# Layer 3's loads made in layer 2's last units, its first heads split by tokens, and both score halves of a quad together

## The chip, the cores and the metric

One core of a Trainium2 chip runs the whole kernel. The metric is the device time of one execution in microseconds, the median of several runs.

## The reference

Three layers follow one another on 4 sequences of 1024 tokens with 256 channels, all in float32. Each ends with a residual sum and a layer norm. Layer 1 is causal attention with a batch norm on its projections, layer 2 is cross attention with 8 heads of 128 to one context of 616 tokens, and layer 3 is causal self attention with rotary positions, 16 heads of 16, followed by a mixture of 8 experts of which 2 are taken. The change touches the end of layer 2 and the attention of layer 3, which is this:

```python
q_in = _apply_rope(xh, sin, cos).reshape(B, S, E)
k_in = q_in
v_in = x
...
q = (q_in @ Wq.T + bq).reshape(B, S, H, D)
k = (k_in @ Wk.T + bk).reshape(B, S, H, D)
v = (v_in @ Wv.T + bv).reshape(B, S, H, D)
scores = jnp.einsum('bqhd,bkhd->bhqk', q, k) * scale
scores = jnp.where(causal[None, None], scores, jnp.asarray(-jnp.inf, dtype=scores.dtype))
attn = jax.nn.softmax(scores, axis=-1)
ctx = jnp.einsum('bhqk,bkhd->bqhd', attn, v).reshape(B, S, E)
attn_out = ctx @ out_proj_w.T + out_proj_b
x1 = _layer_norm(x + attn_out, ln1_w, ln1_b)
```

## The kernel before

`build` calls layer 1, layer 2, layer 3's attention and the experts in order. Each works in blocks; a block ends when all five engines are through, and its semaphores are cleared in a block of their own. Within a block each engine runs its own instructions in the order written, and semaphores tie the engines together. Products that need full precision are made from a high part and a low part of each operand (`mm3`, L81 to L83: three matmuls): ScalarE writes the high part, VectorE subtracts it from the full value for the low part.

**Layer 2** (`layer2`) goes through 8 chunks of 512 tokens with 8 heads each, 64 units; `tensor_order2` writes TensorE's order by hand. The heads' outputs go round a ring of 12 tiles, `outT`; of the last two chunks' heads chunk 6 has tiles 0 to 7 and chunk 7 tiles 8 to 11 and 0 to 3. At the end of a chunk four output projections (`project_out`, L926) follow, VectorE adds the residual (`residual`, L1055 and on), GpSimd takes the root, VectorE normalises, and SP stores the chunk (L827). In the last chunk nothing is left to overlap these four.

**Layer 3's start.** `load_layer3` is a block of its own: SP issues 20 loads (L1257, L1258, L1273), ScalarE and VectorE split the weights (`split`, L1116 and L1122), GpSimd fills `V` and the three `ks` tiles with ones (L1281, L1283), TensorE multiplies the value bias through the output weights (L1292). The next block begins with VectorE's rotation of both chunks of 512 tokens (`first_rotation`, L1757 to L1764: cosine product, two sine products, sum). TensorE transposes the rotated tokens (L1490), projects queries and keys (`project_qk`, four tiles of 128 rows by two chunks), ScalarE and VectorE evict with the bias (L1655, L1775).

**Heads.** A phase handles 4 heads of one sequence; there are 16 phases. `load_heads` (L1419) on SP copies a phase's rows into `qs` and `ks`, 24 copies each: per head three of queries and three of keys, since the high and low parts are stacked so that one matmul of 48 rows makes all three products.

**Fills and scores.** A softmax needs the row maxima. For these the scores are computed first with the queries in rows, 20 "fills" per phase (`fill`, L1520, masks L1530), into a ring of three PSUM banks, two banks a fill. VectorE takes the maxima (L1784). `transpose_maxima` (L1543) turns them, ScalarE writes their negative (L1663), and SP copies it as a 49th row into `qs` (L1426). Then the scores are computed again with keys in rows (`scores`, L1555, masks L1561), so that the exponential (L1680) needs no further shift. A quad is one block of 128 keys for one chunk of 512 queries and all 4 heads; it has two score halves of two heads each, with a PSUM tile for each half. The weighted sum (`weighted`, L1575) takes a quad with both halves; the one of a quad stands behind the score halves of the next.

**The order of layer 3** is written by `attention_order3`. Per phase it walks over 12 quads; fills of the next phase and side work (rotation, transposes of x, values, projections, output) are spread over the quads by cost. In a quad's turn come the next quad's first half, some of the side work, the next quad's second half, the weighted sum of this quad, and more side work. When a chunk of queries is done ScalarE copies the sums out (`raw_copy`, L1670), just ahead of the exponential of a second half. Every engine takes its instructions of layer 3 in this one order. The first phase is different: its fills stand ahead of all its quads, with the values and the last projections among them.

## Time and profile before

| | us |
|---|---|
| median of 3 runs | 2266.65 (2265.77 to 2270.15) |
| the profiled execution | 2275.92 |
| its span, first to last instruction | 2274.1 |
| TensorE busy | 1984.8 (87%) |
| VectorE busy | 1424.8 (63%) |
| ScalarE busy | 1181.0 (52%) |
| GpSimd busy | 349.1 (15%) |
| TensorE's mean granted clock | 0.926 of 2.4 GHz |

The profile is one execution on the chip. PE is TensorE, DVE VectorE, ACT ScalarE, POOL GpSimd, SPq and ACTq the queues on which SP and ScalarE issue DMAs. Times count from the span's start. A timeline row gives start, duration, engine, line, operation, output and inputs with shapes and a count; brackets at its end give the idle time before it and who ended that. The ends of matmuls are modelled, so neighbouring ones overlap in the rows; distances between starts are the better measure.

### The profile page before, as it was taken

How to read it: one execution, taken by the hardware profiler on the slowest of the kernel's cores; microseconds unless marked ns; L12 is line 12 of the kernel's file. 1: busy time of each engine (PE TensorE's matmuls, PEld its weight loads, DVE VectorE, ACT ScalarE, POOL GpSimd, SP SyncE). 2: the span in 40 equal slices, each digit the busy share in tenths (PEclk: the TensorE clock that was granted, in tenths of full speed). 3: DMA queues.
4: the chain of work that ended last, by engine and by line, in shares of the span. 5: the costliest groups of instructions: out<-in, count | busy, mean ns of one | idle time of the engine just before them, and what ended most of it. 6: DMA issues, size and time to landing. Idle time of an engine off the chain costs nothing. (4 is left out here: it accounts for less than half of the span.)

```text
span 2274.1 us, 36337 instructions
## 1 busy us (share of the span) xinstructions
PE 1984.8 (87%) x13220; PEld 1479.6 (65%) x13220; DVE 1424.8 (63%) x3108; ACT 1181.0 (52%) x2121; POOL 349.1 (15%) x450
## 2 busy tenths in 40 slices
PE   8899868999999999999935888888888988739996
PEld 6788737888888888888823444444444443426775
DVE  1577646767677676776634566666666666327776
ACT  0344426868777786777611455555555545412231
POOL 0222200000000000000022012122030020114455
PEclk9899979999999999999966899999989888859998
DMA  4102030000000000000023213122221221040110
GB/s 144 56 22 72 20 113 10 10 1 19 15 6 19 1 20 1 10 10 1 10 82 56 48 29 57 29 66 39 48 48 23 35 35 42 1 136 29 56 38 28
DMA packets 69214, 84.60 MB, mean 37 GB/s; under 512 B 15064, under 2 KB 60208, under 8 KB 68784
## 3 DMA queue, kind: packets, MB, share of 16 engines
q1 hardware_dynamic: 67904, 81.56, 14.6%
q8 instruction: 109, 1.79, 0.3%
q10 hardware_dynamic: 1136, 0.73, 0.1%
q14 instruction: 65, 0.53, 0.1%
HBM read 40.04 MB, written 16.78 MB: 25 GB/s over the span
## 5 line engine op out<-in xcount | busy, mean ns | idle before, releaser
L1784 DVE TENSOR_REDUCE soft_mx<-soft_bank 128x1 f32<-128x512 f32 (+3 forms) x640 | 377.4, 631 | 142.8 <-PE soft_bank L1530 110.6
L1680 ACT ACTIVATE soft_pT<-soft_psS 128x1024 f32<-128x1024 f32 (+3 forms) x384 | 301.4, 811 | 182.7 <-PE soft_psS L1561 139.8
L1032 DVE TENSOR_TENSOR attn_pT<-attn_ring,attn_pT 128x512 fp32r<-128x512 f32 (+1 forms) x320 | 218.5, 683 | 134.2 <-ACT attn_pT L962 134.0
L962 ACT ACTIVATE attn_pT<-attn_ring 128x512 fp32r<-128x512 f32 (+1 forms) x320 | 193.8, 606 | 135.9 <-PE attn_ring L910 68.9
L1520 PE MATMUL soft_bank<-keep_ks,soft_qs 48*128 48x512 f32 (+3 forms) x768 | 162.5, 443 | 101.6 <-DVE soft_mx L1784 79.5
L1010 DVE TENSOR_REDUCE attn_nmax<-attn_psS 128x1 f32<-128x616 f32 x256 | 203.5, 795 | 53.8 <-PE attn_psS L83 51.9
L1520 PEld LDWEIGHTS soft_bank<-keep_ks,soft_qs 48*128 48x128 f32 x768 | 75.8, 198 | 213.7 <-DVE soft_mx L1784 147.2
L952 ACT ACTIVATE attn_prob<-attn_prob,attn_rinv 128x616 f32<-128x616 f32 x256 | 203.6, 830 | 0.0
L943 ACT ACTIVATE attn_prob<-attn_psS,attn_nmax 128x616 f32<-128x616 f32 x256 | 199.9, 785 | 3.9 <-DVE attn_nmax L1010 3.4
L910 PE MATMUL attn_ring<-keep_ident,attn_prob 128*128 128x128 f32 (+1 forms) x1280 | 191.2, 272 | 1.0 <-DVE attn_pT L1032 0.6
L1575 PE MATMUL soft_psO<-soft_pT,keep_V 128*32 128x512 f32 (+3 forms) x1536 | 183.6, 553 | 2.3 <-ACT soft_pT L1680 2.3
L910 PEld LDWEIGHTS attn_ring<-keep_ident,attn_prob 128*128 128x128 f32 (+1 forms) x1280 | 157.3, 138 | 27.9 <-DVE attn_pT L1032 1.7
L1555 PE MATMUL soft_psS<-soft_qs,keep_ks 49*128 49x512 f32 (+3 forms) x768 | 159.9, 424 | 11.1 <-ACT soft_pT L1680 8.4
L81 PE MATMUL attn_psS<-keep_K,attn_q 128*128 128x308 f32 x512 | 166.4, 325 | 3.0 <-ACT attn_prob L943 1.6
L83 PE MATMUL attn_psS<-keep_K,attn_q 128*128 128x308 f32 x512 | 155.7, 304 | 0.0
L82 PE MATMUL attn_psS<-keep_K,attn_q 128*128 128x308 f32 x512 | 155.6, 304 | 0.0
L81 PE MATMUL attn_psO<-attn_pT,keep_V 128*128 128x512 f32 (+1 forms) x320 | 147.3, 460 | 0.0
L2262 DVE SCALAR_TENSOR_TENSOR moe_acc<-moe_psE,moe_gate,moe_acc 128x256 f32<-128x256 f32 x256 | 110.8, 477 | 52.7 <-PE moe_psE L83 44.8
L83 PE MATMUL attn_psO<-attn_pT,keep_V 128*128 128x512 f32 (+1 forms) x320 | 126.3, 395 | 0.0
L82 PE MATMUL attn_psO<-attn_pT,keep_V 128*128 128x512 f32 (+1 forms) x320 | 125.9, 394 | 0.0
L851 POOL TENSOR_TENSOR attn_rstd<-attn_veps,keep_nhalf 128x1 f32<-128x1 f32 x32 | 17.7, 552 | 671.1 <-DVE attn_veps L1061 671.1
L926 PE MATMUL attn_ring<-keep_Wout,attn_outT 128*128 128x256 f32 x512 | 115.3, 379 | 0.9 <-DVE attn_outT L1048 0.9
(298 smaller groups left out, 4248.8 us busy)
## 6 DMA issues: line engine op xcount, KB each, us to landing
soft_qs<-soft_qk SPq DMA_DIRECT2D x192, 64.0 KB, 2.3
keep_ks<-soft_qk SPq DMA_DIRECT2D x192, 64.0 KB, 2.4
x_layer<-attn_xn SPq DMA_DIRECT2D x12, 512.0 KB, 2.9
keep_xs<-x_layer SPq DMA_DIRECT2D x5, 1024.0 KB, 5.6
fold_x_all<-in_x SPq DMA_DIRECT2D x4, 1024.0 KB, 13.0
keep_xT<-in_xT SPq DMA_DIRECT2D x4, 1024.0 KB, 6.5
x_attended<-keep_xs SPq DMA_DIRECT2D x8, 512.0 KB, 3.2
keep_x<-x_attended SPq DMA_DIRECT2D x4, 1024.0 KB, 5.6
```

Source lines behind the costliest of these rows:

```text
L81: nc.tensor.matmul(out, al, bh, start=start, stop=False)
L82: nc.tensor.matmul(out, ah, bl, start=False, stop=False)
L83: return nc.tensor.matmul(out, ah, bh, start=False, stop=stop)
L910: last = nc.tensor.transpose(bank[0:rows, t * P:(t + 1) * P], prob[:, u % 2 * TPC + t, j * P:j * P + rows], ident[:, :])
L943: nc.scalar.activation(prob[:, u % 2 * TPC + t, :].rearrange("p (a w) -> p a w", a=2), psS[n % 2][:, :, 0:JH], ACT.Exp, bias=nmax[:, n % N ...
L952: nc.scalar.activation(prob[:, u % 2 * TPC + t, :], prob[:, u % 2 * TPC + t, :], ACT.Copy, scale=rinv[:, n % NS:n % NS + 1]).then_inc(norm ...
L962: nc.scalar.activation(pT[0][0:rows, g % PT_RING, :], ring[at["p", u, j] % RING][0:rows, :], ACT.Copy).then_inc(p_hi, 1)
L1010: nc.vector.tensor_reduce(nmax[:, n % NS:n % NS + 1], psS[n % 2][:, :, 0:JH], XY, ALU.max, negate=True).then_inc(max_done, 1)
L1032: nc.vector.tensor_tensor(pT[1][0:rows, g % PT_RING, :], ring[at["p", u, j] % RING][0:rows, :], pT[0][0:rows, g % PT_RING, :].bitcast(F32) ...
L1520: last = nc.tensor.matmul(ps[p][:, i * wd:(i + 1) * wd], qs[G % RING3][rows, z, t * P:(t + 1) * P], ks[G % RING3][rows, z, c * CHUNK:c * C ...
L1680: nc.scalar.activation(pT[:, (2 * u + z) % 4, :, 0:wd], psS[z][:, :, 0:wd], ACT.Exp, scale=SCALE3).then_inc(exp_done, 1)
L1784: nc.vector.tensor_reduce(heads, bank[at[name] % RING3][:, 0:len(zs) * wd].rearrange("p (z w) -> p z w", w=wd), X, ALU.max).then_inc(dve_r ...
```

## The change

Tiles that layer 3 needs at its start (weights `W`, `xs`, `cos`, `sin`, masks, biases) are now allocated around layers 2 and 3 as `hand`. The weights share tiles with layer 2's query weights, `xs` with its input. `load_layer3` moves into layer 2's block: its SP part goes ahead of the last store, into `outT` tiles 4 to 7 and rows of `prob` that are free by then, ScalarE's part behind its last copy, VectorE's split in two halves between the last residuals. The product of value bias and output weights goes away; the bias is added as the context is evicted. GpSimd's fills of `V` and `ks` move into the attention's block, with a rotation of chunk 1 between them, while VectorE rotates chunk 0 in two column halves. The two norm vectors are loaded later.

In the first phase queries and keys of chunk 0 are projected first, their heads are copied for the first 512 tokens (18 copies on SP, 6 on ScalarE's queue), and fills of these tokens go ahead; the second 512 tokens follow in two parts (`load_later`), and the fills that need them stand between the first four quads. For all phases the two score halves of a quad now stand next to each other, ahead of the side work that was between them.

```diff
+            rawW = outT[:, OUT_RING - H2:H2, :].rearrange("p n t -> p (n t)").rearrange("p (k d) -> p k d", k=CT)
+            maskf = prob[:, 0:2, :].rearrange("p n j -> p (n j)")[:, 0:6 * P].rearrange("p (i h q) -> p i h q", i=3, h=2)
...
+                    def load_layer3():
+                        sp.wait_ge(y_ps, (ALL_CHUNKS - 1) * TPC)
+                        sp.dma_start(rawW[:, :, 0:3 * C], io["Win"].rearrange("(k p) d -> p k d", p=P)).then_inc(W3_in, 16)
+                        sp.dma_start(rawW[:, :, 3 * C:4 * C], io["Wo3"].rearrange("(k p) d -> p k d", p=P)).then_inc(W3_in, 16)
+                        sp.wait_ge(p_ps, block(UNITS - 1, 0))
+                        for i, name in enumerate(("mask", "maskT", "ident")):
+                            sp.dma_start(maskf[:, i, 0, :], io[name]).then_inc(masks_in, 16)
+                            for h in range(2):
+                                sp.dma_start(maskf[HALF * (1 - h):HALF * (2 - h), i, 1, :], io[name][HALF * h:HALF * (h + 1), :]).then_inc(masks_in, 16)
+                        sp.wait_ge(xb_done, ALL_CHUNKS * TPC)
+                        for c in range(CHUNKS):
+                            sp.wait_ge(out_st[c], 16)
+                        for dst, src in ((xs[:, :, :], x_next[0:T, :].rearrange("(n p) c -> p n c", p=P)),
+                                         (hand["cos"][:, :, :], io["cos"].rearrange("(n p) d -> p n d", p=P)),
+                                         (hand["sin"][:, :, :], io["sin"].rearrange("(n p) d -> p n d", p=P)),
+                                         (hand["bqk"][:, :], io["bqk"]), (hand["bvT"][:, :], io["bvT"]),
+                                         (hand["bo"][:, :], io["bo"].partition_broadcast(P))):
+                            sp.dma_start(dst, src).then_inc(hand_in, 16)
...
+                        if c == ALL_CHUNKS - 1:
+                            load_layer3()
...
+                    act.wait_ge(W3_in, 32)
+                    act.wait_ge(q_ps, UNITS)
+                    nc.scalar.activation(hand["W"][0][:, :, :], rawW, ACT.Copy).then_inc(W3_hi, 1)
+                    act.wait_ge(masks_in, 16 * MASK_LOADS)
+                    nc.scalar.activation(hand["identb"][:, :, :], maskf[:, 2, :, :], ACT.Copy)
+                    nc.scalar.activation(hand["maskTb"][:, :, :], maskf[:, 1, :, :], ACT.Copy)
+                    for z in range(2):
+                        nc.scalar.activation(hand["maskb"][:, :, z, :], maskf[:, 0, :, :], ACT.Copy)
...
+                    def layer3_low(k):
+                        dve.wait_ge(W3_hi, 1)
+                        nc.vector.tensor_tensor(hand["W"][1][:, k, :], rawW[:, k, :], hand["W"][0].bitcast(F32)[:, k, :],
+                                                ALU.subtract)
...
+                        if t < CT:
+                            layer3_low(t)
...
+KS_SET, V_SET, CONSTS3 = (1, 3, 4), (2, 5), 6
...
+    early = [("fill", 0, n) for n in range(EARLY)]
+    late = [("fill", 0, n) for n in sorted(range(EARLY, len(FILLS)), key=lambda n: FILLS[n][3] != (0,))]
+    first = [("qk", 0, m, c) for c in range(CHUNKS) for m in (0, CT)]
+    others = [name for name, _ in heads(0, 1)]
+    before = [name for name, _ in values(0, 0)]
+    behind = [name for name, _ in values(0, 1)]
+    order = [name for name, _ in rotated(0, 0)] + first[:2] + [name for name, _ in rotated(0, 1)] + [("first",)] + first[2:]
+    order += before + behind[:CT] + others[:2]
+    for n, name in enumerate(early):
+        order += [name] + (others[2 + n // 2:3 + n // 2] if n in (1, 3) else [])
+    order += [("mt", 0, 0)] + late[:2] + [("s", *quads[0], z) for z in range(2)]
+    late = late[2:]
     for G in range(PHASES):
...
+        if G == 0:
+            weight[:TPC] = [0.0] * TPC
...
+            if G == 0 and i < TPC:
+                if i + 1 < TPC:
+                    order += [("s", *quads[u + 1], z) for z in range(2)]
+                order += late[:2] + [("pv", *quads[u])] + behind[CT + i:CT + i + 1] + late[2:4 if i + 1 < TPC else None]
+                late = late[4:]
+                if i + 1 == TPC:
+                    order += [("mf", 0, 0), ("mt", 0, 1)] + [name for _, name in side[:2]]
+                    order += [("s", *quads[u + 1], z) for z in range(2)]
+                    put = 2
+                    spent = 0.0
+                continue
...
-                order.append(("s", *quads[u + 1], 0))
+                order += [("s", *quads[u + 1], z) for z in range(2)]
             spent += weight[i] * 0.5
             put = take_until(side, put, spent / sum(weight))
-            if u + 1 < len(quads):
-                order.append(("s", *quads[u + 1], 1))
...
-def load_layer3(nc, io, w, x_prev, out_st):
...
+                return HEAD_LOADS * (G // RING3 + (G % RING3 > 0))
+            def head_parts(G, z, cols, halves=(0, 1)):
+                g = G % GROUPS
+                q, k = g // 2, CT + g // 2
+                for p in halves:
+                    h = 4 * g + 2 * z + p
+                    rows = slice(h % 8 * D3, h % 8 * D3 + D3)
+                    for part, (dst, src) in enumerate(((qs, qk[0][rows, q, cols]), (qs, qk[0][rows, q, cols]), (qs, qk[1][rows, q, cols]),
+                                                       (ks, qk[0][rows, k, cols]), (ks, qk[1][rows, k, cols]), (ks, qk[0][rows, k, cols]))):
+                        to = 64 * p + part % 3 * D3
+                        yield dst[G % RING3][to:to + D3, z, cols].bitcast(F32), src.bitcast(F32)
...
+                        if G < RING3:
+                            sp.wait_ge(consts, KS_SET[G])
+                        for z in range(2):
+                            for dst, src in head_parts(G, z, slice(0, T)):
+                                sp.dma_start(dst, src).then_inc(heads_in[G % RING3], 16)
...
+                    def load_first():
+                        sp.wait_ge(dve_read, by_dve["qk", 0, CT, 0])
+                        sp.wait_ge(consts, KS_SET[0])
+                        for z in range(2):
+                            for dst, src in head_parts(0, z, slice(0, CHUNK), (0, 1) if z == 0 else (0,)):
+                                sp.dma_start(dst, src).then_inc(first_in, 16)
+                    def load_later(z):
+                        sp.wait_ge(dve_read, by_dve["qk", 0, CT, CHUNKS - 1])
+                        for dst, src in head_parts(0, z, slice(CHUNK, T)):
+                            sp.dma_start(dst, src).then_inc(later_in[z], 16)
 
...
+                    load_first()
+                    load_later(0)
                     load_x(1)
-                    load_heads(0)
+                    load_maxima(0, 0)
+                    load_later(1)
                     load_heads(1)
-                    for c in range(CHUNKS):
-                        load_maxima(0, c)
+                    load_maxima(0, 1)
+                    load_heads(2)
+                    sp.dma_start(w["ln1w"][:, :], io["ln1w"].partition_broadcast(P)).then_inc(ln_in, 16)
+                    sp.dma_start(w["ln1b"][:, :], io["ln1b"].partition_broadcast(P)).then_inc(ln_in, 16)
                     for G in range(PHASES):
...
+                            pe.wait_ge(first_rope[c], k + 1 if c == 0 else 1)
...
+                        if G == 0 and n == 0:
+                            pe.wait_ge(first_in, HEAD_LOADS)
+                        if G == 0 and n in (EARLY, EARLY + 1):
+                            pe.wait_ge(later_in[n - EARLY], HEAD_LOADS // 2)
...
-                            pe.wait_ge(act_read, by_act["v", b, NT // 2 - 1])
+                            pe.wait_ge(act_read, by_act["v", b, (c + 1) * TPC // 2 - 1])
...
+                        act.wait_ge(slot_ps, at["ct", b, c, k] + 1)
+                        nc.scalar.activation(rT[0][:, k, c * CHUNK:(c + 1) * CHUNK], bank[at["ct", b, c, k] % RING3][:, :], ACT.Identity,
+                                             bias=w["bvT"][:, k:k + 1]).then_inc(act_read, 1)
+                    def first_heads():
+                        act.wait_ge(dve_read, by_dve["qk", 0, CT, 0])
+                        act.wait_ge(consts, KS_SET[0])
+                        for dst, src in head_parts(0, 1, slice(0, CHUNK), (1,)):
+                            act.dma_start(dst, src).then_inc(first_in, 16)
...
+                    def first_rotation():
+                        n, r, r2 = slice(TPC, 2 * TPC), rotated_at(0, 1), ctx[:, TPC:2 * TPC, :]
+                        nc.gpsimd.tensor_tensor(r.rearrange("p n (h d) -> p n h d", h=H3), xs[0][:, n, :].rearrange("p n (h d) -> p n h d", h=H3),
+                                                w["cos"][:, n, :].unsqueeze(2).to_broadcast([P, TPC, H3, D3]), ALU.mult).then_inc(cos_first[1], 1)
+                        for z in range(2):
+                            nc.gpsimd.tensor_tensor(in_pairs(r2)[:, :, :, :, z], in_pairs(xs[0][:, n, :])[:, :, :, :, 1 - z],
+                                                    sines(n, z), ALU.mult).then_inc(cos_first[1], 1)
+                        pool.wait_ge(cos_first[1], 3)
+                        nc.gpsimd.tensor_tensor(r, r, r2, ALU.add).then_inc(first_rope[1], 1)
...
+                    nc.gpsimd.memset(ks[0][:, :, :].bitcast(F32), 1.0).then_inc(consts, 1)
+                    first_rotation()
+                    nc.gpsimd.memset(V[0][:, :, :], 1.0).then_inc(consts, 1)
+                    for i in range(1, RING3):
+                        nc.gpsimd.memset(ks[i][:, :, :].bitcast(F32), 1.0).then_inc(consts, 1)
+                    nc.gpsimd.memset(V[1][:, :, :], 1.0).then_inc(consts, 1)
+                    nc.gpsimd.memset(w["nhalf"][:, :], -0.5).then_inc(consts, 1)
+                    pool.wait_ge(consts, CONSTS3)
...
+                    def first_rotation(k):
+                        n, cols = slice(0, TPC), slice(k * P, (k + 1) * P)
+                        def heads(x):
+                            return x.rearrange("p n (h d) -> p n h d", d=D3)
+                        def pairs(x):
+                            return x.rearrange("p n (h i two) -> p n h i two", i=D3 // 2, two=2)
+                        r, r2, x = rope[:, :, cols], rope2[:, :, cols], xs[0][:, n, cols]
+                        nc.vector.tensor_tensor(heads(r), heads(x), w["cos"][:, n, :].unsqueeze(2).to_broadcast([P, TPC, H3 // CT, D3]),
+                                                ALU.mult).then_inc(cos_first[0], 1)
                         for z in range(2):
-                            nc.vector.tensor_tensor(in_pairs(rope2[:, :, :])[:, :, :, :, z], in_pairs(xs[0][:, n, :])[:, :, :, :, 1 - z],
-                                                    sines(n, z), ALU.mult).then_inc(cos_done, 1)
-                        dve.wait_ge(cos_done, 3 * (c + 1))
-                        nc.vector.tensor_tensor(r, r, rope2[:, :, :], ALU.add).then_inc(rope_done, 1)
+                            nc.vector.tensor_tensor(pairs(r2)[:, :, :, :, z], pairs(x)[:, :, :, :, 1 - z], sines(n, z, H3 // CT),
+                                                    ALU.mult).then_inc(cos_first[0], 1)
+                        dve.wait_ge(cos_first[0], 3 * (k + 1))
+                        nc.vector.tensor_tensor(r, r, r2, ALU.add).then_inc(first_rope[0], 1)
 
```

## Rows read from the trace of the kernel before

**Rows 1.** Windows: busy us of PE, PEld, DVE, ACT, POOL, clock, DMA share, GB/s.
```profile
1180.00:1216.00 36.00, 11.58 (x42) 9.36 (x44) 12.89 (x16) 5.14 (x8) 0.00 (x0) 0.59 0.37 77
1216.00:1265.00 49.00, 36.32 (x191) 24.12 (x192) 28.89 (x49) 8.12 (x13) 13.14 (x12) 0.71 0.19 31
```

**Rows 2.** Timeline, SP and DVE: first load and first rotation of layer 3.
```profile
1155.37 0.37 SPq L1257 DMA_DIRECT2D load_Wf<-in_Win  x1
...
1180.30 1.23 DVE L1757 TENSOR_TENSOR soft_rope<-keep_xs,keep_cos 128x1024 f32<-128x1024 f32 x1 [1.51 <-PEq L71]
```

**Rows 3.** Timeline: first projection, second one's low part, head copies, first fill.
```profile
1189.39 0.78 PE L81 MATMUL soft_bank<-soft_rT,keep_W 128*128 128x512 f32 x1
...
1195.14 0.75 DVE L1775 SCALAR_TENSOR_TENSOR soft_qk<-soft_bank,keep_bqk,soft_qk 128x512 fp32r<-128x512 f32 x1 [1.33 <-ACT soft_qk L1655]
...
1198.68 1.85 SPq L1419 DMA_DIRECT2D soft_qs<-soft_qk  x3
...
1215.76 0.69 PE L1520 MATMUL soft_bank<-keep_ks,soft_qs 48*128 48x128 f32 x4 [18.62 <-DMA keep_ks<-soft_qk]
```

**Rows 4.** Timeline, all engines: layer 2's last units and the old split.
```profile
1107.98 0.36 SPq L827 DMA_DIRECT2D x_layer<-attn_xn  x1
...
1129.05 0.60 ACT L962 ACTIVATE attn_pT<-attn_ring 104x512 fp32r<-104x512 f32 x1 [0.83 <-PE attn_psO L83]
...
1132.63 14.05 PE L926 MATMUL attn_ring<-keep_Wout,attn_outT 128*128 128x256 f32 x64 [0.88 <-DVE attn_outT L1048]
...
1139.82 0.42 DVE L1055 TENSOR_TENSOR attn_xn<-attn_ring,attn_xn 128x256 f32<-128x256 f32 x1 [2.16 <-PE attn_ring L926]
...
1161.06 1.91 ACT L1116 ACTIVATE keep_W<-load_Wf 128x2048 fp32r<-128x2048 f32 x1 [31.41 <-DMA load_Wf<-in_Wo]
...
1163.01 2.29 DVE L1122 TENSOR_TENSOR keep_W<-load_Wf,keep_W 128x2048 fp32r<-128x2048 f32 x1 [13.70 <-ACT keep_W L1116]
```

**Rows 5.** Line L1789 (ns min/median/max), then the timeline at its longest.
```profile
L1789 DVE TENSOR_TENSOR soft_mf<-soft_mx x16: 163/175/1664, 1264.3 to 1941.9; 128x16 f32<-128x16 f32 x16
...
1392.89 2.38 POOL L1704 TENSOR_TENSOR soft_rope<-soft_rope 128x1024 f32<-128x1024 f32 x1
...
1393.63 1.66 DVE L1789 TENSOR_TENSOR soft_mf<-soft_mx 128x16 f32<-128x16 f32 x1
```

**Rows 6.** Timeline, POOL: the three ks fills, and a rotation's two sine products.
```profile
1159.46 5.29 POOL L1283 MEMSET keep_ks<- 128x2048 f32 x3
...
1244.54 2.96 POOL L1701 TENSOR_TENSOR soft_rope<-keep_xs,keep_sin 128x512 f32<-128x512 f32 x2
```

**Rows 7.** Lines of PE, 1215 to 1265; then the timeline of one v.
```profile
L1483 PE MATMUL soft_bank<-keep_ident,keep_xs 128*128 128x128 f32 x16 | 4.0, 398 | 0.0
...
1224.73 0.58 PE L81 MATMUL soft_bank<-keep_W,soft_xT 128*128 128x256 f32 x1
...
1227.59 0.60 PE L1520 MATMUL soft_bank<-keep_ks,soft_qs 48*128 48x512 f32 x2
```

**Rows 8.** Waits of PE, 1310 to 1940: us in total, times, longest us.
```profile
PE soft_bank L1520 <- DVE soft_mx L1784: 65.3, 106, 1.7
PE soft_psS L1555 <- ACT soft_pT L1680: 5.7, 15, 1.0
```

**Rows 9.** Timeline of phase 14: a chunk's start, and a quad with fills.
```profile
1917.46 2.87 ACT L1680 ACTIVATE soft_pT<-soft_psS 128x1024 f32<-128x1024 f32 x3
...
1918.55 0.49 PE L1555 MATMUL soft_psS<-soft_qs,keep_ks 49*128 49x512 f32 x2
...
1925.18 2.62 DVE L1784 TENSOR_REDUCE soft_mx<-soft_bank 128x1 f32<-128x512 f32 x4
...
1926.00 0.50 PE L1520 MATMUL soft_bank<-keep_ks,soft_qs 48*128 48x512 f32 x2 [0.83 <-DVE soft_mx L1784]
1926.32 0.43 PE L1555 MATMUL soft_psS<-soft_qs,keep_ks 49*128 49x512 f32 x2
1926.67 1.07 PE L1575 MATMUL soft_psO<-soft_pT,keep_V 128*32 128x512 f32 x8
```

## What the change will do to the time

> **What bounds the kernel now.** I read the windows by stage first. In them TensorE is full only in layer 2; between layer 2 and layer 3's fills there is a hole: of 36 us TensorE works 11.6, at a mean granted clock of 0.59, so at the lower of its two levels (0.5, 1.2 GHz) most of the time; in the 49 us after that it is 0.71 [rows 1]. Next the timeline of that hole. Layer 3's weights are asked for only at 1155.37, when layer 2's block has ended, and the first rotation starts at 1180.30, after all loads, their splitting and a second block end [rows 2]. Then rotation, transposes and four projections run one behind the other, the queue of SP issues 24 copies of 0.62 us each, and the first fill comes at 1215.76, after 18.62 us in which TensorE waited for that DMA [rows 3]. The chain of waits of the page ends in layer 4 and names none of this, but each of these steps waits for the one before it, so time taken out here comes off the end. Last I read who waits for whom in the 630 us of layer 3's even run: TensorE waits 65.3 us, in 106 places, for the reduces of a fill [rows 8]; the third part of the change goes for these.
>
> **The sum's base** is the profiled execution: span 2274.1, time 2275.92 us, 9.3 above the median of 2266.65. Differences are taken on its rows and then put on the median.
>
> **Loads made in layer 2.** What is added there has cover. SP issued the store before the last at 1107.98, so the two weight loads go at 1108. The masks need unit 62's transposes, over before ScalarE's last copy, one of unit 63, at 1129.05; they and six more loads are 15 issues of up to 0.62 us, 9 us in all: issued by 1138 at the latest. The last store, which is queued behind them, isn't ready before the last output tile, 1132.63 + 14.05 = 1146.7. ScalarE's split (1.91 us) and four mask copies start at 1129.7, when its last copy is over. VectorE's split (2.29 us, now two halves of 1.15) stands between the last output tiles, where VectorE sits idle 2.16 us each time because TensorE needs 14.05 us for the four [rows 4]. Cost: nothing; without that cover 2.3 us.
>
> **From block start to the first fill.** The new block starts where the old loads did, at 1155.4. VectorE rotates chunk 0 in two column halves: a whole chunk is a product of 1.23 us [rows 2], two half-width products and a sum, 3.7 us, so 2.1 us for the first half with the wait before its sum. GpSimd meanwhile fills ks0 (5.29 us for three, 1.8 each) and then rotates chunk 1 with a product that I take at the 2.38 us of its sum (as many elements), two of 1.5 [rows 6] and the sum. Here the two engines meet. An instruction of VectorE that reads two SBUF tensors took 0.175 us in the median and 1.66 once: it began at 1393.63 and ended at 1395.29, as GpSimd's sum (1392.89 + 2.38) did [rows 5]. I take this for every product and sum of the second half, since GpSimd always has its next one ready: 2.1 + 2.4 + 0.6 + 1.5 + 0.4 + 1.5 + 0.4 + 2.4 + 0.7 = 12.0 us after block start. Without such turns it would be 4.2. Transposes, copy and subtraction of the last half: 2.6 us, an estimate between 1.7 (1180.30 to 1189.39 less two rotations of 3.7) and 3.5. The first two projections and their two evictions take 6.5 us (1189.39 to 1195.14 + 0.75) [rows 3]. So the first head copy goes at 1155.4 + 12.0 + 2.6 + 6.5 = 1176.5, before 1198.68. Halving the tokens doesn't halve an issue of 0.62 us; but 18 on SP and 6 on ScalarE's queue side by side take 11.2 us in place of 15.2, and with the 1.9 us of landing seen before the heads lie ready at 1189.7. TensorE then has two projections, four x transposes, two v and two more projections in its own order; my count ends at 1191.7. **The first fill comes 24.1 us earlier**; bounds: 32.0 without these turns, 20 if ScalarE's six issues (3.7 us, with two evictions queued behind them) hold up the projections in full.
>
> The Trainium skill (SBUF — State Buffer, Who interferes with whom) has the rule behind the 1.66 us: VectorE instructions with two SBUF inputs and GpSimd instructions that read SBUF lock each other out for a whole instruction, while one that only writes does not. The trace agrees in its one long case; by the rule the sum is the one above, with the memset harmless; with no lock it would be 7.9 us smaller in time.
>
> **From the first fill to phase 1.** Before, 20 fills shared TensorE with four x (4.0 us in all), four v and four projections. A v takes 2.9 us at 1.2 GHz (1224.73 to 1227.59) [rows 7], a projection moves as many columns; at 2.4 GHz half. Four x, two v and two projections now lie ahead of the first fill, under the head copies: 4.0 + 4 x 1.4 to 2.9, 9.8 to 15.6 us. Part of that filled waits for reduces, which stay, as fills now stand next to each other. Against it stands SP's order: load_later(1) and load_heads(1) are queued behind load_maxima(0, 0), 40 issues of 0.62 us from about 1206, so phase 1's first fill can't start before 1233; my count of TensorE reaches it about then. I take **9.5 us**, bounds 5 and 13. Dropping psB and load3 is inside the 24.1. Bias in the context's evictions adds, by an estimate, 0.1 us to each on both engines: **0.3 us** for the last two, at the end, hidden elsewhere.
>
> **Both score halves together.** In phases 1 to 14 only one thing moves: the second half goes ahead of the fills that stood between the halves. Eight quads of a phase have such fills, four have none. A fill is read by two reduces of 0.65 us (2.62 for four), so the bank that the next fill lacks comes free about 1.37 us after a fill's start (two reduces and a handover). Before, fill, first half, fill: 0.34 + 0.43 us of work, 0.6 to 0.8 us of waiting ([0.83] at 1926.00), then the second half at 1926.32 and the weighted sum (1.07) [rows 9]. After, both halves stand in that gap: 0.43 us of the wait is used, and the weighted sum covers the next gap. Each such quad gains about 0.4 us, not more, since VectorE is then busy 2.62 of 2.75 us. At a chunk's start the second half has to wait for an exponential: at 1918.55 it began as the exponential begun at 1917.46 ended, and the fill ahead of it was free work. There the change loses 0.34. Five quads with 0.4 less two with 0.34 give 1.3 us a phase, 18.5 in 14 phases, **19 us** with phase 0's second chunk (of 65.3 us of waiting [rows 8], 30%). ScalarE has room: two exponentials of 1.02 end about 2.5 us after a first half starts, the next second half comes after 3.2. Bounds: 34 (0.4 in six quads of each phase, nothing lost), and minus 5 (the losses only, where projections and x fill the gaps already).
>
> **Sum:** 24.1 + 9.5 + 19 - 0.3 = 52.3 us: 2275.92 becomes 2223.6, the median 2266.65 becomes 2214.
>
> **Rivals.** *No turns*, if VectorE gets all four products through before GpSimd reads: 7.9 us more, 2206. For it: the turn was seen on a tiny instruction only. *The pairs give nothing*, as VectorE, 2.62 of 2.75 us busy in such a quad, or ScalarE's copies take the wait over: 2266.65 - 33.3 = 2233. *The loads don't shorten the start*: a wait in the new queue order holds layer 2's end or the heads, so that the first fill gains nothing: 2266.65 - 9.5 - 19 + 0.3 = 2238. Against it: 8 us of room, at the least, between the last load's issue and the last store. *Slower:* every quad with fills behaves like the one at a chunk's start, the second half waiting for ScalarE with the fill no longer ahead of it: 118 quads (6 in phase 0) at 0.34 us, 40 us, against 33.3 won: 2273. It decides from 0.28 us a quad; TensorE's waits for an exponential are 5.7 us in 15 places now [rows 8], so I give it little.
>
> **Chances.** Forecast 0.55, no turns 0.15, pairs nothing 0.22, start not shortened 0.05, slower 0.03. Within 0.2% (4.5 us, about what a measurement of this kernel can tell from no change) lies what falls between the last two, 0.02, which I take from the fourth; slower 0.03, faster 0.95. The range leaves out the slower case and the ends of the bounds: from 2192 (no turns, pairs at 34) to 2238 (pairs nothing, a short start).
>
> **What would show it.** The first rotation's products on VectorE near 2.4 us each in the second half, and the first fill near 1192 in the span (1184 says no turns). Phase 1's first scores 34 us earlier in the span than before. In the even run the waits of fills for reduces at 40 us or less, those of score halves for exponentials still under 15. It is wrong if TensorE's clock stays at the lower level through the first phase (each us of work there costs two), or if the head copies of 512 tokens take other than 0.62 us each.

## The result and the profile after

| | before | after |
|---|---|---|
| median of 4 runs, us | 2266.48 (2265.77 to 2270.15) | 2239.56 (2234.28 to 2247.21) |
| profiled execution / its span, us | 2275.92 / 2274.1 | 2242.52 / 2240.7 |
| TensorE's mean granted clock | 0.926 | 0.927 |

The ratio is 0.9881 (95% interval 0.9847 to 0.9914): 27 us faster, where 52 were forecast and 28.5 was the least that the range held. Timed again in a second series, with the experiments below, the ratio was 0.9852 (0.9825 to 0.9879), 32 us. I take the steps in turn.

**Loads.** Timeline of the kernel after: layer 3's loads on SP, and layer 2's last store behind them.

```profile
1106.96 0.51 SPq L837 DMA_DIRECT2D attn_outT<-in_Win  x1
...
1131.16 0.43 SPq L852 DMA_DIRECT2D share_bo<-in_bo  x1
1147.90 0.38 SPq L831 DMA_DIRECT2D x_layer<-attn_xn  x1
```

All loads are issued 16.7 us before the store that they might have held up. They cost nothing, as forecast against [rows 4]: the block behind layer 2 starts at 1153.46 in the span, and started at 1155.37 before.

**Start to first fill.** Timeline of the kernel after, GpSimd, VectorE, SP and TensorE, from the attention block's start.

```profile
1153.46 1.80 POOL L1777 MEMSET keep_ks<- 128x2048 f32 x1 [6.15 <-POOLq L71]
1153.50 0.69 DVE L1815 TENSOR_TENSOR soft_rope<-share_xs,share_cos 128x512 f32<-128x512 f32 x1 [5.63 <-PEq L71]
...
1155.22 2.57 POOL L1725 TENSOR_TENSOR soft_ctx<-share_xs,share_cos 128x1024 f32<-128x1024 f32 x1
1155.51 2.83 DVE L1815 TENSOR_TENSOR soft_rope<-share_xs,share_cos 128x512 f32<-128x512 f32 x1
...
1161.63 2.71 DVE L1821 TENSOR_TENSOR soft_rope<-soft_rope 128x512 f32<-128x512 f32 x1
...
1173.47 1.85 SPq L1422 DMA_DIRECT2D soft_qs<-soft_qk  x3
...
1189.91 0.44 PE L1540 MATMUL soft_bank<-keep_ks,soft_qs 48*128 48x128 f32 x4 [0.21 <-DVE soft_qk L1835]
```

VectorE's cosine product took 0.69 us beside GpSimd's fill of `ks` and 2.83 beside its product; the second half ended 10.9 us after the start (12.0 forecast), the first head copy went 20.0 after it (21.1), the first fill 36.45 after it (36.3). Two misses of about a us cancel in that last number: the rotation was 1.1 us shorter than forecast, and from the first head copy to the first fill it took 16.4 us, not 15.2. In the span it is 25.9 us earlier than in [rows 3] (24.1 forecast). Three copies of 512 tokens take 1.85 us to issue, as three of 1024 did [rows 3].

**First phase and even run.** Windows of the kernel after: first fill to the maxima of phase 0's second chunk (ScalarE's copy of them), to those of phase 1's, to those of phase 15's (the even run), to the end. Columns as in [rows 1]: busy us of PE, PEld, DVE, ACT, POOL, then granted clock, DMA share, GB/s.

```profile
1189.90:1239.90 50.00, 33.98 (x222) 19.32 (x222) 25.80 (x44) 9.00 (x15) 10.22 (x8) 0.69 0.33 66
1239.90:1293.70 53.80, 45.35 (x278) 19.65 (x280) 25.19 (x45) 18.88 (x25) 0.00 (x0) 0.53 0.27 55
1293.70:1913.60 619.90, 544.66 (x5050) 290.33 (x5050) 412.33 (x772) 335.72 (x488) 97.95 (x104) 0.93 0.23 41
1913.60:2240.70 327.10, 252.16 (x1228) 182.43 (x1228) 194.59 (x666) 92.45 (x167) 126.14 (x173) 0.88 0.15 50
```

Windows of the kernel before, the same stretches:

```profile
1215.80:1265.70 49.90, 37.22 (x194) 24.59 (x194) 28.89 (x49) 8.17 (x14) 13.14 (x12) 0.71 0.19 31
1265.70:1305.40 39.70, 34.86 (x358) 16.88 (x360) 25.09 (x45) 24.16 (x32) 0.00 (x0) 0.92 0.34 68
1305.40:1944.00 638.60, 555.36 (x5050) 293.52 (x5050) 412.32 (x772) 342.53 (x488) 97.83 (x104) 0.92 0.23 40
```

In the second stretch TensorE has fewer instructions than before (278 for 358, four quads having gone ahead) and is busy longer, at 0.53 of full speed. Phase 1's first scores come at 1285.23, 14.9 us earlier than before, not 34. Timeline of TensorE in the kernel after, where it waits in the first phase, phase 1's first fill, one weighted sum and phase 1's first scores; SP's last copies for phase 1; then phase 1's first scores in the kernel before.

```profile
1202.55 1.01 PE L1563 MATMUL soft_bank<-share_ident,soft_mx 128*4 128x128 f32 x4 [1.45 <-DVE soft_mx L1844]
...
1205.16 0.79 PE L1540 MATMUL soft_bank<-keep_ks,soft_qs 48*128 48x512 f32 x2 [0.87 <-DVE soft_mx L1844]
1207.81 0.79 PE L1575 MATMUL soft_psS<-soft_qs,keep_ks 49*128 49x512 f32 x2 [1.85 <-DMA soft_qs<-soft_mT]
...
1239.78 0.69 PE L1540 MATMUL soft_bank<-keep_ks,soft_qs 48*128 48x128 f32 x4
...
1245.05 1.22 PE L1575 MATMUL soft_psS<-soft_qs,keep_ks 49*128 49x512 f32 x4 [2.49 <-DMA soft_qs<-soft_mT]
...
1249.10 1.93 PE L1595 MATMUL soft_psO<-soft_pT,keep_V 128*32 128x512 f32 x8
...
1285.23 0.77 PE L1575 MATMUL soft_psS<-soft_qs,keep_ks 49*128 49x512 f32 x2
```

```profile
1228.33 1.85 SPq L1415 DMA_DIRECT2D keep_ks<-soft_qk  x3
```

```profile
1300.14 0.47 PE L1555 MATMUL soft_psS<-soft_qs,keep_ks 49*128 49x512 f32 x2
```

The weighted sum takes 1.93 us here and 1.07 at the higher clock [rows 9]. The waits of the even run, kernel after, 1290 to 1920:

```profile
PE soft_bank L1540 <- DVE soft_mx L1844: 46.1, 86, 1.4
...
PE soft_psS L1575 <- ACT soft_pT L1711: 18.3, 31, 0.9
```

Fills wait 46 us for reduces in place of 65, score halves 18 us for exponentials in place of 6 [rows 8]. The prediction's signs were 40 or less and under 15: both are missed.

### The profile page after: what moved, and what is told of

Same layout as the page of the kernel before. It is cut to its first block and busy times, and to the rows that moved or that the text cites. A ratio compares the mean times of both kernels' runs of the same rounds, so it can differ in the third digit from the quotient of the medians.

```text
span 2240.7 us, 36337 instructions
## 1 busy us (share of the span) xinstructions
PE 1982.8 (88%) x13216; PEld 1477.1 (66%) x13216; DVE 1428.2 (64%) x3106; ACT 1173.7 (52%) x2121; POOL 359.4 (16%) x453
## 5 line engine op out<-in xcount | busy, mean ns | idle before, releaser
L1711 ACT ACTIVATE soft_pT<-soft_psS 128x1024 f32<-128x1024 f32 (+3 forms) x384 | 292.9, 812 | 193.0 <-PE soft_psS L1581 144.3
L1045 DVE TENSOR_REDUCE attn_nmax<-attn_psS 128x1 f32<-128x616 f32 x256 | 203.7, 796 | 53.9 <-PE attn_psS L83 52.1
L936 PE MATMUL attn_ring<-share_ident,attn_prob 128*128 128x128 f32 (+1 forms) x1280 | 191.2, 272 | 1.0 <-DVE attn_pT L1067 0.6
L936 PEld LDWEIGHTS attn_ring<-share_ident,attn_prob 128*128 128x128 f32 (+1 forms) x1280 | 157.5, 138 | 27.8 <-DVE attn_pT L1067 1.6
L1575 PE MATMUL soft_psS<-soft_qs,keep_ks 49*128 49x512 f32 (+3 forms) x768 | 149.2, 429 | 26.8 <-ACT soft_pT L1711 20.9
```

The costliest lines, as they stand in the source:

```text
L936: last = nc.tensor.transpose(bank[0:rows, t * P:(t + 1) * P], prob[:, u % 2 * TPC + t, j * P:j * P + rows], ident[:, :])
L1045: nc.vector.tensor_reduce(nmax[:, n % NS:n % NS + 1], psS[n % 2][:, :, 0:JH], XY, ALU.max, negate=True).then_inc(max_done, 1)
L1711: nc.scalar.activation(pT[:, (2 * u + z) % 4, :, 0:wd], psS[z][:, :, 0:wd], ACT.Exp, scale=SCALE3).then_inc(exp_done, 1)
```

## The experiments

All medians below were timed beside runs of the kernel before on the same chip (medians 2271 to 2277 us); differences of 5 us and less between runs of different sets are within their spread, so the verdicts rest on stretches of the traces where these are given. "Stretch" is the time from the maxima of phase 0's second chunk to those of phase 1's.

### Is it the clock?

**The changed kernel again**, no edit.

> The changed kernel as it is, as the base on the same chip as the next three. Both theories: 2234 to 2247, as it was; its second chunk of the first phase at the lower clock (53 to 55 us between the maxima of phase 0's and phase 1's second chunk).

Measured: 2244.05 us (2234.45 to 2249.61). Its profile, windows of the first two stretches:

```profile
1191.20:1241.20 50.00, 33.97 (x222) 19.33 (x222) 25.78 (x44) 9.00 (x15) 10.18 (x8) 0.69 0.32 66
1241.20:1282.50 41.30, 30.69 (x278) 14.58 (x280) 25.16 (x45) 18.31 (x25) 0.00 (x0) 0.84 0.35 72
```

The expectation of 53 to 55 us failed, usefully. The same 278 instructions, with VectorE as busy as before, took 41.3 us at 0.84 where they took 53.8 at 0.53. The clock came up for good near 1255 here, near 1294 there. The nine executions fall into two groups: a mean clock of 0.932 to 0.934 gives 2234 to 2239 us, 0.924 to 0.927 gives 2242 to 2250. This stretch alone does not make the groups: the two profiled executions differ by 12.5 us in it and by 3.6 in all, as the stretch behind the even run took 327.1 us in the one and 332.7 in the other.

**Zeros in the first phase's waits.**

```diff
+ def idle(n, to, fresh):
+     for _ in range(n):
+         nc.tensor.matmul(to, zero[:, :], identb.rearrange("p i d -> p (i d)"), start=fresh, stop=fresh)
...
+ n = (9 if which[0] == 0 and which[1] < EARLY else 6) if before in ("fill", "mt") else 2 if before == "s" else 0
...
  does[what](*which)
```

> The changed kernel with products of zeros on TensorE (128x32 weights of zero, 256 columns, 2 to 9 at a time) just ahead of its waits from the first fill to the end of the first phase's quads; what they add is zero or is overwritten, so nothing else is changed. They fill the waits, so that the granted clock can stay up. Theory C (the clock's lower level costs the first phase its gain): clock near 1.0 from 1195 to 1290, the stretch between the maxima of phase 0's and phase 1's second chunk falls from 53.8 us to 40 to 44, time 2226 to 2231. Theory S (the fills' order itself, 2.25 fills a quad with VectorE's reduces behind each, sets the stretch): the clock rises but the stretch stays above 49, time 2235 to 2241. If the zeros overshoot the waits at the lower clock, the time is over 2241.

Measured: 2228.13 us (2225.46 to 2233.73), stretch 42.7 us. Theory C holds, by the times: all four lie below the nine of the changed kernel (2234.28 to 2249.61), and the median is 11 to 16 us lower, by work that computes nothing. The stretch by itself would not show it, as the changed kernel's better execution has 41.3 us. The clock still fell at 1210, in a wait of 2.39 us for the copied maxima, and at 1245, among waits of 0.5 to 0.9 us for maxima and exponentials.

**Zeros, more of them, and no turns** (also a version that beats both kernels).

```diff
+ n = 24 if what == "s" and which[1] == 0 else 8
+ if what == "r" and which[0] == 0 and which[1] == 0:
+     n = 8
...
+ pool.wait_ge(first_rope[0], CT)
...
```

> The changed kernel with GpSimd's rotation behind VectorE's, products of zeros as in the run with zeros, 24 in place of 8 ahead of the first scores (where the clock fell at 1210 in a wait of 2.39 us for a DMA), and 8 or 6 ahead of the first transposes and projections. Theory C: 11 us for the clock as in the run with zeros, 3.4 for the turns as in that run, 2 to 4 for the fall at 1210: 2219 to 2225, the clock near 1.0 from 1195 to 1245 and the maxima of phase 1's second chunk at 1275 to 1279. Theory S (the first phase is set by VectorE's reduces): no more than the 11 us, 2227 to 2232.

Measured: 2221.80 us (2220.09 to 2223.47), ratio 0.9753 (0.9737 to 0.9768). First fill to the maxima of phase 1's second chunk, windows:

```profile
1185.20:1229.70 44.50, 40.37 (x342) 25.39 (x343) 25.78 (x44) 8.76 (x14) 10.20 (x8) 0.96 0.36 73
1229.70:1268.60 38.90, 34.31 (x332) 17.29 (x333) 25.16 (x45) 18.28 (x24) 0.00 (x0) 1.00 0.37 76
```

83.4 us in place of 103.8 or 91.3, and five executions within 3.4 us of each other.

**The same, without the zeros ahead of phase 1's fills.**

```diff
- if what == "fill" and (which[0] == 0 or (which[0] == 1 and out < 2 * QUADS)):
+ if what == "fill" and which[0] == 0:
```

> The run with zeros and no turns, whole maxima, without the zeros ahead of phase 1's fills only. Theory C: the waits of 0.87 us between neighbouring fills are open again and the clock falls in the stretch in some executions: 38 to 41 us where it stays up, 50 to 54 where it falls, times 2221 to 2234, spread over more than the 3.4 us of the run with zeros. Rival (only the waits of phase 0 let the clock fall): stretch 38 to 41 us in the profile and 2219 to 2224 in all executions.

Measured: 2227.47 us, from 2215.93 to 2237.40; the profiled execution was the fastest, stretch 40.2 us. The spread of 21 us is what theory C said: without these zeros the outcome is open again. Where the slower executions lost their time was not seen, as only the fastest was profiled.

### What is the new order worth at equal clock?

**Old order of the first phase** (24 copies of 1024 tokens, 20 fills, then the quads).

```diff
+ order = [name for name, _ in rotated(0, 0) + rotated(0, 1) + heads(0, 0)]
+ order += [name for _, name in merged(fills(0), values(0, 0) + values(0, 1) + heads(0, 1), 0.0)] + [("mt", 0, 1)]
...
- load_later(0)
```

> The changed kernel with the first phase in the order of before (all rotations and four projections, 24 copies of 1024 tokens on SP, then the 20 fills with values and projections among them, then the quads), but layer 3's loads in layer 2 and the halves together as changed. By the prediction's step (the split of the heads by tokens brings the first fill about 7 us and the new order a further 9.5) this is slower than the changed kernel: 2250 to 2257. Theory C or S (what the split wins is lost again up to phase 1's second chunk, where the changed kernel is only 11.7 us ahead of before): first fill near 1197, then 88 to 90 us to the maxima of phase 1's second chunk as before, so 1286 against 1293.7, and 2231 to 2240.

Measured: 2242.45 us, first fill at 1194.94, 97.4 us from there to the maxima of phase 1's second chunk. The time lies between the two expected ranges. Beside 2239.6 and 2244.0 it is the changed kernel's time: as the changed kernel stands, split and new order bring next to nothing.

**Old order with zeros and no turns**, both edits above together, the zeros placed anew, 120 of them ahead of the first fill. These end 5.7 us before the first fill, which waits for its copies, so they don't delay it.

> The run with zeros and no turns, but with the first phase in the order of before (24 copies of 1024 tokens on SP, 20 fills, then the quads) and zeros in its waits too (120 ahead of the first fill, 6 between neighbouring fills), so that both orders are compared at the higher clock. The prediction's step (split 7 us up to the first fill, new order 9.5 us more): 2236 to 2240, with about 93 us from the first fill to the maxima of phase 1's second chunk against 83.5 with the new order. Rival (the new order is worth nothing at equal clock): 2226 to 2230, both stretches within 3 us.

Measured: 2239.88 us (2234.48 to 2245.81). Windows of the two stretches:

```profile
1197.60:1244.00 46.40, 40.98 (x270) 26.43 (x270) 29.15 (x49) 8.14 (x14) 13.23 (x12) 0.90 0.20 33
1244.00:1283.60 39.60, 36.48 (x379) 17.50 (x381) 25.16 (x45) 23.38 (x33) 0.00 (x0) 0.96 0.37 75
```

The time agrees with the prediction's step and not with its parts. From the block's start to the first fill the old order takes 39.9 us and the new 29.1, 10.8 less where the expectation had 7; behind it 86.0 against 83.4, 2.6 less where the prediction had 9.5. Neither comparison is quite on equal terms. GpSimd's wait holds up the old order, which needs chunk 1 rotated before its heads (38.5 us to the first fill in the run before this one, without that wait and without zeros). And the old order's windows are at 0.90 and 0.96, the new one's at 0.96 and 1.00: after the 5.7 us the clock was down until about 1207.

**Short maxima in phase 1**, first with the zeros, then without those ahead of phase 1's fills.

```diff
- bank[at[name] % RING3][:, 0:len(zs) * wd].rearrange("p (z w) -> p z w", w=wd)
+ bank[at[name] % RING3][:, 0:len(zs) * wd].rearrange("p (z w) -> p z w", w=wd)[:, :, 0:wd // 4 if G == 1 else wd]
```

> The run with zeros and no turns, with VectorE's maxima of phase 1 alone taken over the first quarter of each fill's columns (so the computation leaves out three quarters of that search; any shift serves the softmax). This asks why the stretch between the maxima of phase 0's and phase 1's second chunk takes 38.9 us at the higher clock with 8 quads in it (new order) and 39.6 with 12 (old order). Theory F (20 fills paced by their reduces, 0.65 us each and two behind a fill, whatever number of quads stands there): with reduces near 0.3 us the stretch falls to 29 to 33 us. Rival (TensorE's own work, 34.3 of 38.9 us busy, and the exponentials set it): 36.5 to 39.

> As the run with short maxima of phase 1 (which leaves out three quarters of their search), but with no zeros ahead of phase 1's fills, as these had become the wait. Theory F (fills paced by their reduces): the stretch falls from 37.1 to 29 to 33 us, the clock staying up since the waits are short. Rival (TensorE's work and exponentials): 35.5 to 37.5 us at the same clock.

Measured: 2221.24 us, stretch 37.1; without those zeros 2224.38 us, stretch 38.0. The first tells little, as the zeros had become the wait. In the second the clock fell for some 10 us at the stretch's start, so I compare its rest only: windows from the transposed sums of chunk 0 on, whole maxima (the run without the zeros ahead of phase 1's fills, above), then short ones.

```profile
1241.00:1267.80 26.80, 20.99 (x226) 10.60 (x224) 21.25 (x38) 11.88 (x18) 0.00 (x0) 1.00 0.32 76
```

```profile
1244.30:1267.60 23.30, 20.38 (x226) 10.27 (x224) 9.07 (x37) 11.49 (x16) 0.00 (x0) 1.00 0.34 82
```

12 us less on VectorE give 3.5 us (2.2 in the whole stretch, 38.0 against 40.2). The reduces pace the crowded fills in part; theory F, with 6 to 10 us, was too strong.

**Two more fills into the wait for the copied maxima.**

```diff
- order += [("mf", 0, 0), ("mt", 0, 1)] + [name for _, name in side[:2]]
+ order += [("mf", 0, 0), ("mt", 0, 1)] + [name for _, name in side[:4]]
...
- put = 2
+ put = 4
...
```

> The run with zeros and no turns, with four fills of phase 1 in place of two between the maxima of phase 0's second chunk and the scores that need them. Theory M (the wait for the copied maxima, 4.3 us from ScalarE's copy to the scores, costs the new order; two fills more fit into it): the stretch between the maxima of phase 0's and phase 1's second chunk falls from 38.9 to 36 to 37.5 us, time 2218 to 2221. Rival (the fills are paced by their reduces wherever they stand): 38.5 to 40, time 2220 to 2225.

Measured: 2225.67 us, stretch 42.6. Theory M falls: the wait was filled, but the first quads behind it had no fills left between them, waited 0.9 us each for exponentials, and the clock was at 0.50 from 1240 to 1245. That fall is part of the 42.6, so the run doesn't price the wait alone.

### The turns of VectorE and GpSimd

```diff
+ pool.wait_ge(first_rope[0], CT)
```

> One wait added to the changed kernel: GpSimd begins the rotation of chunk 1 only when VectorE has ended both halves of chunk 0. By the theory that the two engines take turns (2.83, 3.33 and 2.71 us for products and sum that took 0.69, 0.76 and 0.69 in the first half) the second half of the rotation then takes about 2.2 us in place of 8.9, the first head copy goes 6 to 8 us earlier (1166 to 1167 in place of 1173.5), the first fill 5 to 8 us earlier, and the time falls to 2232 to 2236. Rival: chunk 1's rotation, which now begins 3 us later, and TensorE at its lower clock hold the first fill where it is: 2238 to 2242. If the long times were not turns but something of the second half itself, the products stay at 2.8 us.

Measured: 2239.57 us (2227.40 to 2243.87). Timeline, the second half of the rotation, then GpSimd's:

```profile
1158.82 0.68 DVE L1816 TENSOR_TENSOR soft_rope<-share_xs,share_cos 128x512 f32<-128x512 f32 x1
1159.42 0.76 DVE L1819 TENSOR_TENSOR soft_rope<-share_xs,share_sin 128x256 f32<-128x256 f32 x2
1160.21 0.69 DVE L1822 TENSOR_TENSOR soft_rope<-soft_rope 128x512 f32<-128x512 f32 x1
...
1160.98 2.35 POOL L1726 TENSOR_TENSOR soft_ctx<-share_xs,share_cos 128x1024 f32<-128x1024 f32 x1 [2.41 <-DVE soft_rope L1822]
...
1170.01 1.85 SPq L1422 DMA_DIRECT2D soft_qs<-soft_qk  x3
```

The long products were turns: 0.68, 0.76 and 0.69 us now. The first fill comes 29.7 us after the block's start, not 36.45, so the turns cost 6.8 us there. The stretch then was 53.9 at the lower clock; the median doesn't show the gain apart from its spread.

### The two score halves together

**Apart again in the changed kernel, together in the kernel before, apart in the first phase alone.** The edit of the first; the second makes the reverse one, the third the same for phase 0 only.

```diff
  if u + 1 < len(quads):
-     order += [("s", *quads[u + 1], z) for z in range(2)]
+     order.append(("s", *quads[u + 1], 0))
  spent += weight[i] * 0.5
  put = take_until(side, put, spent / sum(weight))
+ if u + 1 < len(quads):
+     order.append(("s", *quads[u + 1], 1))
```

> The changed kernel (2239.6) with the two score halves apart again, the side work between them as before, in all quads but phase 0's first four; all else as changed. Theory P (the prediction's step, pairs worth 19 us): 2258, 2255 to 2262. Theory Q (pairs worth about half of it or less, since the waits for reduces fell from 65.3 to 46.3 us in the even run but those of score halves for exponentials rose from 5.7 to 16.9): 2244 to 2251. Theory R (pairs give nothing and the whole loss against the forecast lies here): 2237 to 2242.

> The kernel before with nothing changed but that both score halves stand together in all quads. Theory P (19 us): ratio to before 0.990 to 0.993. Theory Q (the trace of the changed kernel gave 620 us for the even run against 627 with the halves apart, so 7 us): ratio 0.996 to 0.998. Theory T (the halves together let TensorE's clock stay up through the even run where it at times falls with the halves apart, as at 1850 to 1890 in the trace of before, so the median gains more than two traces at full clock show): 0.990 to 0.993 with the even run of the profile still near 620 us, and times that lie closer together than those of before.

> The changed kernel with the halves apart in the first phase alone (its second chunk), together everywhere else. With the halves apart everywhere this stretch took 45.0 us and the clock rose at 1260; with them together 53.8 and the clock stayed down to 1293. Theory C (in this stretch the pairs leave the fills next to each other with a wait between them, and the lower clock lasts): stretch 44 to 46 us, time 7 to 9 us under the changed kernel. Rival: it was chance whether the clock rose in that run; the stretch then stays at 50 to 54 and the time within 3 us of it.

Measured: apart 2260.11 us (2247.43 to 2279.27), 16 to 21 more than the changed kernel in its two series, with the even run at 626.8 us in the fastest execution, which is the profiled one. The time is theory P's, but that even run is only 5 to 7 us longer than the changed kernel's (619.9 and 621.9). Together in the kernel before: 2254.34 us, ratio 0.9894 (0.9877 to 0.9912), even run 620.0; its four executions lie within 6.5 us, those of before beside it within 20. Apart in the first phase alone: 2251.97 us, stretch 53.4 at the lower clock, so theory C for that run falls: the same order of this stretch ran once with the clock up at 1260 and once without. The time, 8 us above the changed kernel of the same series, is in neither range, and its cause stays open.

**Apart, with zeros and no turns.**

> The run with zeros and no turns (2221.8), with the halves apart in all quads, where the first phase holds its clock in both. Theory P (19 us in the even run as forecast): 2238 to 2243. Theory Q (7 us, the rest seen in other comparisons was the first phase's clock): 2227 to 2231. Theory T (7 us at full clock, but with the halves apart the clock falls in the even run in some executions): times spread over 10 us or more, from 2228 up to 2245.

Measured: 2231.69 us (2226.01 to 2237.17), 9.9 more than with the halves together, spread over 11 us, as theory T had it; even run 635.5 against 622.9, the first in the slowest of its five executions. Waits of TensorE's fills from 1270 to 1890, apart and together:

```profile
PE soft_bank L1543 <- DVE soft_mx L1876: 64.2, 104, 1.7
```

```profile
PE soft_bank L1541 <- DVE soft_mx L1874: 46.8, 84, 1.4
```

**The kernel before again**, no edit.

> The kernel before, for a second profile of its even run and its first phase. Theory T: where the clock stays up between 1310 and 1950, phases take what they take with the halves together plus 1.4 us (40.2 for 38.8), 627 us in all; where it falls, phases are 5 to 9 us longer in that place, and it need not be the place of the first profile (1850 to 1890). Rival: again 638 us with the same fall at 1850 to 1890, so a property of this order and no chance.

Measured: one execution of 2271.16 us, even run 628.1. Windows, first fill on:

```profile
1215.40:1266.60 51.20, 38.49 (x194) 26.16 (x194) 29.00 (x49) 8.14 (x14) 13.13 (x12) 0.69 0.19 30
1266.60:1311.40 44.80, 40.03 (x358) 18.83 (x360) 25.08 (x45) 24.57 (x33) 0.00 (x0) 0.77 0.30 60
1311.40:1939.50 628.10, 545.64 (x5050) 289.35 (x5050) 412.24 (x772) 342.05 (x488) 97.96 (x104) 0.94 0.23 41
```

The fall at 1850 to 1890 of the first profile is not there: that was chance. With the halves apart the even run took 638.6, 628.1, 626.8 and 635.5 us (mean 632.3), together in thirteen profiles 616.5 to 625.8 (mean 620.9).

## Why the prediction was wrong

Means of the two profiles of each kernel, from which the steps can be added up (the medians moved by 27 us in the first series and 32 in the second):

| step | forecast | before | after | measured |
|---|---|---|---|---|
| span's start to first fill | -24.1 | 1215.6 | 1190.5 | -25.1 |
| first fill to maxima of phase 1's second chunk | -9.5 | 92.8 | 97.6 | +4.8 |
| to maxima of phase 15's second chunk | -19 | 633.4 | 620.9 | -12.4 |
| to the end | +0.3 | 330.0 | 329.9 | -0.1 |
| sum | -52.3 | | | -32.8 |

**Loads, and block start to first fill: right** in mechanism, and in size but for the two misses of a us that cancel. The turns were forecast at 7.9 us and cost 6.8. The Trainium skill (SBUF — State Buffer, Who interferes with whom) says that a VectorE instruction with two SBUF inputs and a GpSimd instruction that reads SBUF shut each other out while one that only writes does not. The trace agrees: 0.69 us beside the memset, 2.83 beside the product.

**From the first fill to phase 1: this step failed.** It took four x, two v and two projections out of the fills' stretch and credited their work as 9.5 us of time; the stretch became 4.8 us longer. (Its lower sum, 4.0 + 4 x 1.4, is 9.6 and not 9.8, which changes nothing.) SP's queue kept to the count: the last copies for phase 1 are issued from 1228.33 on, so that its first fill could have started by 1233, as counted. It was TensorE that did not reach this fill then, but at 1239.78. Two things were left out.

First, the clock. The last sentence of the prediction had it as what would make it wrong, yet the range held no price for it. The new order puts fills next to each other and the first scores right behind their maxima, and waits open there (0.87, 1.45, 1.85, 2.49 us). The first stretch is at no lower clock for it than before (0.69 in both profiles after, 0.71 and 0.69 before, with waits for reduces in the old order too). The second is: 0.53 and 0.84 after, 0.92 and 0.77 before, and whether the clock comes up early in it differs from execution to execution: 41.3 or 53.8 us for the same instructions. Zeros in the waits, which only add work to TensorE, gave 11 to 16 us, with more of them and no turns 22 us against the same kernel on the same chip. From the first fill to the maxima of phase 1's second chunk, four profiles of the old order without zeros took 89.6 to 97.4 us (mean 94.6) and five of the new 91.3 to 103.8 (mean 99.2); with zeros the old one took 86.0 and the new one 83.4. So a loss of some 4.6 us became a gain of 2.6: about 7 of the 14.3 us by which this step missed go with the clock, the other 7 are there at the higher clock too. Which wait brings the clock down, and why it comes up early in one execution and not in another, stays open. The Trainium skill (TensorE: Matmul & The Clock Gate, A second HAM failure mode: psum-queue depth-cycling) tells of a kernel whose clock swings as TensorE idles briefly and often while PSUM banks turn over; the windows at 0.53 and 0.84, with fills waiting for a ring of three banks, agree.

Second, at the higher clock the order is worth 2.6 us at the most, the old one having had a little more low clock in that comparison. The four quads moved ahead of phase 1's fills bring their own work into the first stretch, and each of the two stretches now has a wait for copied maxima: from ScalarE's copy to the scores that need it 4.2 to 5.6 us, with two fills under it, where in the old order the scores of chunk 0 stood there and nothing waited for the copies. And the stretch behind hardly shortens for having 8 quads and not 12 (38.9 against 39.6), since nearly as many fills share it. 3.5 us of it are reduces, by the run with short maxima; how the rest divides between exponentials and TensorE's own work stays open, as moving two fills only moved the wait.

**Both score halves together: right in mechanism, too large for the phases.** The even run gave 11 to 12 us for 18.5. Over the even run, the fills wait 65 to 66 us for reduces in each of the four profiles with the halves apart and 45 to 48 in each of the thirteen with them together (means 65.6 and 46.9), the score halves 7 and 15 to 18 us for exponentials (means 6.7 and 16.3). So the loss was sized right, 9.6 us for the 9.5 of two quads at 0.34 in 14 phases. The gain was not: 18.7 us of waits went where five quads at 0.4 had counted 28.

Where nothing else interferes a phase gained what was forecast, 1.4 us for 1.3 (40.2 to 38.8 between the maxima of phases 3 and 4, the lowest of each order, both at a clock of 1.00; others with the halves together took up to 40.2, at 0.96). But the three phases in which projections of heads and values of the next sequence share TensorE lost: between the maxima of phases 2 and 3, 6 and 7, 10 and 11 the means rose from 47.0, 48.2 and 47.7 to some 49 us. Part of that is clock: at the same mean clock of 0.96 the three rose by 0.9, 0.7 and 0.2. By an estimate from these, eleven phases at 1.3 us less the three losses come to 12.5, about what was measured. That loss stood in the bounds and was not in the sum.

Whole kernels gave 10 us (first phase held), 16 to 21 (against the changed kernel) and 21 (alone in the kernel before). What exceeds the 6 or 7 us between the shorter profiles with the halves apart and the mean with them together (626.8 and 628.1 against 620.9) goes with even runs that are longer and differ more when the halves stand apart. That the clock falls there by chance is shown by the two profiles of before. It falls with the halves together as well (41.6 us at 1.00 and 46.3 at 0.89 between the maxima of phases 5 and 6, changed kernel and run with zeros and no turns), so that it falls more often with them apart is argued, not shown.

**The rivals.** *No turns* was refuted by the first timeline. *The pairs give nothing* (2233) came nearer to the result than the forecast, but the pairs did gain; most of what was missing lay elsewhere. *The loads don't shorten the start* (2238) came nearest of all, and by luck: the first fill came 25 us earlier. *Slower* (2273) did not come about, as the waits for exponentials rose by 10 us and not by 40.

## What to carry to other kernels

Where work is pulled ahead into a stretch that was full, count what it brings with it: its waits, the copies that it needs at once, and what the stretch behind is then set by. Price TensorE's lower clock as a term of the sum wherever an edit opens waits of a us or two in a row, and profile such a kernel twice before believing one stretch of it. If the clock is the suspect, products of zeros in the waits, run with the old schedule and with the new one, tell it apart from the schedule.

## What was not expected of the hardware

- The same program ran one stretch in 41.3 us or 53.8 us, by when the granted clock went from 0.5 to 1.0.
- Products of zeros that fill waits made a kernel 22 us faster (2244.05 to 2221.80; the turns, worth 6.8 us up to the first fill, were taken out in the same run).
- A reduce over 512 columns took 686 ns and one over 128 took 285 ns in the run with short maxima and zeros: a quarter of the columns took 42% of the time.
